# Three pair groups mixed by ScalarE and GpSimd, w2's load behind the first row store, and preparation in nine steps

## The edit

`STEPS` grows from 8 to 9; group 1 starts a tile earlier and group 3 a tile later; the value matmuls and VectorE's `v_of` go from step 6 to 7, and turning k from 7 to 8. w2's load is issued behind the first row store instead of behind the fourth. The scores, mask and state sum of chunk 6 come ahead of the last tile's `up` and `act_out`, and its numerator ahead of the last `down`. For the groups in `ADDED`, ScalarE now makes both products and GpSimd adds them; the first of these groups is weighed between ScalarE's scalings of the attention result. The sums on TensorE have five PSUM banks instead of three. ScalarE's first q and exponential work of group 0 is put earlier.

```diff
-PREP = {1: 4, 2: 12, 3: 20}
+PREP = {1: 3, 2: 12, 3: 21}
-STEPS = 8
+STEPS = 9
...
-        NUM_BANK = [bank[7]] * (IN_LOOP // NUM) + [bank[1], bank[3], bank[7], bank[1]]
+        NUM_BANK = [bank[7]] * (IN_LOOP // NUM) + [bank[2], bank[3], bank[7], bank[1]]
-        SUM_BANK = (bank[2], bank[4], bank[5])
+        SUM_BANK = (bank[4], bank[5], bank[2], bank[0], bank[6])
...
             for g in range(NG):
                 sp.wait_ge(xn_set[g], 4)
                 sp.dma_start(xn_view[:, 4 * g:4 * g + 4, :], xn[:, 4 * g:4 * g + 4, :]).then_inc(xn_stored, 16)
-            sp.dma_start(w2T[:, :, :], w2T_in.rearrange("(c p) n -> p c n", p=P)).then_inc(w2_in, 16)
+                if g == 0:
+                    sp.dma_start(w2T[:, :, :], w2T_in.rearrange("(c p) n -> p c n", p=P)).then_inc(w2_in, 16)
...
# GpSimd, at its end
+            for i, g in enumerate(ADDED):
+                ts = slice(BACK * g, BACK * (g + 1))
+                pool.wait_ge(second_set, BACK * TOP_K * (i + 1))
+                nc.gpsimd.tensor_tensor(y_in[:, ts, 0, :], y_in[:, ts, 0, :], y_in[:, ts, 1, :], ALU.add).then_inc(both_set, 1)
...
# ScalarE, before the loop
             gated(0)
+            q_negated(0)
...
             gained(1)
+            raised(0)
             gated(1)
             act.wait_ge(first_ready, 1)
             nc.scalar.copy(yx[:, YR - 3, D:2 * D], Y_BANK[:, D:2 * D]).then_inc(first_set, 1)
-            q_negated(0)
-            raised(0)
...
# ScalarE, in the tail
+            def weighed(g):
+                act.wait_ge(y_back[g], 16)
+                for t in range(BACK * g, BACK * (g + 1)):
+                    for k in range(TOP_K):
+                        nc.scalar.activation(y_in[:, t, k, :], y_in[:, t, k, :], ACT.Copy, scale=mix[:, t, k:k + 1]).then_inc(second_set, 1)
+
             for h in range(IN_LOOP // NUM, ATTENDED):
                 scale(h, min(NUM * (h + 1), NT))
-            for g in ADDED:
-                act.wait_ge(y_back[g], 16)
-                for t in range(BACK * g, BACK * (g + 1)):
-                    nc.scalar.activation(y_in[:, t, 1, :], y_in[:, t, 1, :], ACT.Copy, scale=mix[:, t, 1:2]).then_inc(second_set, 1)
+                if h == ATTENDED - 3:
+                    weighed(ADDED[0])
+            for g in ADDED[1:]:
+                weighed(g)
...
# VectorE
             for j in range(FULL):
+                if j == FULL - 1:
+                    masked(IN_LOOP)
+                    summed_to(IN_LOOP)
                 act_out(j)
...
-                if step == 6:
+                if step == 7:
                     v_of(g)
...
                 if g in ADDED:
-                    i = ADDED.index(g)
-                    for n, t in enumerate(range(BACK * g, BACK * (g + 1))):
-                        dve.wait_ge(second_set, BACK * i + n + 1)
-                        nc.vector.scalar_tensor_tensor(y_in[:, t, 0, :], y_in[:, t, 0, :], mix[:, t, 0:1], y_in[:, t, 1, :],
-                                                       ALU.mult, ALU.add).then_inc(both_set, 1)
-                    dve.wait_ge(both_set, BACK * (i + 1))
+                    dve.wait_ge(both_set, ADDED.index(g) + 1)
                     nc.vector.tensor_tensor(acc[:, ts, :], acc[:, ts, :], y_in[:, ts, 0, :], ALU.add).then_inc(out_set, 1)
...
# TensorE
-                if step == 6:
+                if step == 7:
                     pe.wait_ge(q_set, g + 1)
                     value_of(g)
-                if step == 7:
+                if step == 8:
                     pe.wait_ge(v_set, g + 1)
                     turn_k(g)
...
             for j in range(FULL):
+                if j == FULL - 1:
+                    pe.wait_ge(turn_set, NG)
+                    scores(IN_LOOP)
                 up(j)
...
-            pe.wait_ge(turn_set, NG)
-            scores(IN_LOOP)
             scores(IN_LOOP + 1)
+            numerator(IN_LOOP)
             down(FULL - 1, e[(FULL - 1) % EB])
...
             for i, g in enumerate(summed):
                 pe.wait_ge(y_back[g], 16)
-                if i > 2:
-                    pe.wait_ge(out_set, LEAVING.index(summed[i - 3]) + 1)
+                if i == 2:
+                    pe.wait_ge(scaled_set, NUM * (IN_LOOP // NUM + 1))
+                    pe.wait_ge(am_set, NT)
+                    pe.wait_ge(state_set, NT - 1)
+                if i > 4:
+                    pe.wait_ge(out_set, LEAVING.index(summed[i - 5]) + 1)
```

More of the change, by code:

```diff
@@ L266, in build @@
         on_pe = [t for g in summed for t in range(BACK * g, BACK * (g + 1))]
-        idle = [j for j in range(3, FULL) if prep_step(j)[1] not in (0, 1, 3, 4, 7)]
-        diagonals = {j: n for n, j in enumerate((idle + [j for j in range(3, FULL) if prep_step(j)[1] in (1, 7)])[:TOP_K * len(on_pe)])}
+        idle = [j for j in range(3, FULL) if prep_step(j)[1] not in (0, 1, 3, 4, 8)]
+        diagonals = {j: n for n, j in enumerate((idle + [j for j in range(3, FULL) if prep_step(j)[1] in (0, 1, 8)])[:TOP_K * len(on_pe)])}
         assert len(diagonals) == TOP_K * len(on_pe)
@@ L520, in _ @@
                     raised(g)
-                if step == 7 or j == 2:
+                if step == 8 or j == 2:
                     turned(g or 0)
@@ L539, in _ @@
                     act.wait_ge(rest_h_ready, i + 1)
-                    nc.scalar.activation(silu[:, 0, :], UP_BANK[1][:, 0:HP], ACT.Tanh, scale=0.5).then_inc(rest_tanh_set, 1)
+                    nc.scalar.activation(silu[:, 0, :], UP_BANK[0][:, 0:HP], ACT.Tanh, scale=0.5).then_inc(rest_tanh_set, 1)
                     act.wait_ge(rest_y_ready, i + 1)
@@ L756, in _ @@
                     dve.wait_ge(rest_tanh_set, i + 1)
-                    nc.vector.scalar_tensor_tensor(silu[:, 0, :], silu[:, 0, :], 1.0, UP_BANK[1][:, 0:HP],
+                    nc.vector.scalar_tensor_tensor(silu[:, 0, :], silu[:, 0, :], 1.0, UP_BANK[0][:, 0:HP],
                                                    ALU.add, ALU.mult).then_inc(rest_silu_set, 1)
                     dve.wait_ge(rest_silu_set, i + 1)
-                    nc.vector.tensor_tensor(hT[:, 0, :], silu[:, 0, :], LIN_BANK[1][:, 0:HP], ALU.mult).then_inc(rest_hT_set, 1)
-            masked(IN_LOOP)
+                    nc.vector.tensor_tensor(hT[:, 0, :], silu[:, 0, :], LIN_BANK[0][:, 0:HP], ALU.mult).then_inc(rest_hT_set, 1)
             for c in range(IN_LOOP, NT):
                 if c + 1 < NT:
-                    summed_to(c)
+                    if c > IN_LOOP:
+                        summed_to(c)
                     masked(c + 1)
@@ L787, in _ @@
                     dve.wait_ge(sum_ready, i + 1)
-                    nc.vector.tensor_tensor(acc[:, ts, :], acc[:, ts, :], SUM_BANK[i % 3][:, 0:BACK * D].rearrange("p (t d) -> p t d", d=D),
+                    nc.vector.tensor_tensor(acc[:, ts, :], acc[:, ts, :], SUM_BANK[i % 5][:, 0:BACK * D].rearrange("p (t d) -> p t d", d=D),
                                             ALU.add).then_inc(out_set, 1)
@@ L1001, in _ @@
                             cs = slice(c * P, (c + 1) * P)
-                            last = nc.tensor.matmul(dst[1][:, cs], wx[:, 0, w, cs], yx[:, j % YR, D:2 * D], start=True, stop=True)
+                            last = nc.tensor.matmul(dst[0][:, cs], wx[:, 0, w, cs], yx[:, j % YR, D:2 * D], start=True, stop=True)
                     last.then_inc(rest_h_ready, 1)
@@ L1011, in _ @@
             for c in range(IN_LOOP, NT):
-                numerator(c)
+                if c > IN_LOOP:
+                    numerator(c)
                 if c + 2 < NT:
@@ L1020, in _ @@
                 pe.wait_ge(y_back[g], 16)
-                if i > 2:
-                    pe.wait_ge(out_set, LEAVING.index(summed[i - 3]) + 1)
+                if i == 2:
[4 more added lines that the diff above has]
+                    pe.wait_ge(out_set, LEAVING.index(summed[i - 5]) + 1)
                 for n in range(BACK):
                     for k in range(TOP_K):
-                        last = nc.tensor.matmul(SUM_BANK[i % 3][:, n * D:(n + 1) * D], diag[:, BACK * g + n, k, :],
+                        last = nc.tensor.matmul(SUM_BANK[i % 5][:, n * D:(n + 1) * D], diag[:, BACK * g + n, k, :],
                                                 y_in[:, BACK * g + n, k, :], start=k == 0, stop=k == 1)
```

## The program it belongs to

```python
xn = _layernorm(x)
x = x + _L0_attn_ref(xn, ...) + _L0_ffn_ref(xn, ...)

# attention, on xn normed again with gain ln_g and bias ln_b
q, k, v = jnp.split(xn @ w_qkv + b_qkv, 3, axis=-1)
k = k * jax.nn.sigmoid(xn @ w_gate + b_gate)
q, k = jax.nn.elu(q) + 1.0, jax.nn.elu(k) + 1.0
attn = jnp.einsum('btd,bsd->bts', q, k) * mask
out_num = jnp.einsum('bts,bsd->btd', attn, v)
out_den = jnp.sum(q * jnp.cumsum(k, axis=1), axis=-1, keepdims=True) + DEN_EPS
return out_num / out_den @ w_proj + b_proj

# experts
scores = jax.nn.softmax(xf @ gate_w.T, axis=-1)
expert_weights, expert_indices = jax.lax.top_k(scores, K)
expert_weights = expert_weights / jnp.sum(expert_weights, axis=-1, keepdims=True)
# for each expert e, on the tokens that chose it:
h = jax.nn.silu(xe @ w1[e].T) * (xe @ w3[e].T)
out = h @ w2[e].T
# then the sum of both results of a token, weighted
```

## Where the time went without the edit

| what | value |
|---|---|
| time, median of 3 runs | 149.16 us (149.06 to 150.61) |
| profiled execution: its time, its span | 147.91 us, 146.2 us |
| busy share PE, PEld, DVE, ACT, POOL | 90%, 81%, 59%, 63%, 63% |
| share of the chain that ended last: PE, DVE, ACT, DMA | 64%, 9%, 9%, 7% |
| w13T load: issued at, lands after | 9.42 us, 9.6 us |
| w2T load: issued at, lands after | 21.66 us, 7.6 us |
| row stores and first nine gathers, issue to landing, least / median / most | 2.2 / 2.5 / 5.5 us |
| GpSimd tensor_scalar 128x128 (L341), four of them | 1.88 us |
| ScalarE weighting 128x128 in the tail (L549), two of them | 0.69 us |
| chunk of attention on TensorE after the loop | four groups of matmuls of 0.22 us in the chain |

### Its profile

One profiled execution on the slowest core, in us unless ns is written; L12 is line 12 of the kernel. 1 busy time (PEld: TensorE's weight loads), 2 busy tenths in 40 slices (PEclk: granted clock), 3 DMA queues, 4 the chain that ended last, 5 costly groups with the idle time before them and its releaser, 6 DMA issues.

```text
span 146.2 us, 3169 instructions
## 1 busy us (share of the span) xinstructions
PE 132.0 (90%) x1030; PEld 117.9 (81%) x1030; DVE 86.7 (59%) x263; ACT 92.6 (63%) x223; POOL 91.6 (63%) x116
## 2 busy tenths in 40 slices
PE   7699599469999999999999899899999999989980
PEld 2597268159998899998889899688999999788970
DVE  1098697409465737745563854473664477666693
ACT  0489596576776668588658757767948787304430
POOL 7705996778888777777777877777743537420000
PEclk9955999999999999999999999999999999999999
DMA  3999859810201111211111111111111010118846
GB/s 97 324 336 397 340 198 231 326 59 18 58 18 54 54 57 39 52 54 58 54 50 61 42 54 54 46 52 50 54 36 39 19 36 20 40 36 247 310 127 185
DMA packets 10432, 16.01 MB, mean 110 GB/s; under 512 B 2000, under 2 KB 6736, under 8 KB 10288
## 3 DMA queue, kind: packets, MB, share of 16 engines
q1 hardware_dynamic: 5776, 9.64, 20.0%
q0 software_dynamic: 2240, 4.59, 10.1%
q10 hardware_dynamic: 2400, 1.57, 3.7%
HBM read 11.41 MB, written 4.39 MB: 108 GB/s over the span
## 4 chain that ended last, share of the span: by engine, by line
PE 64%; DVE 9%; ACT 9%; DMA 7%; issue 4%; POOL 3%; DVEq 1%; ACTq 1%; POOLq 0%
PE bank L932 26%; PE bank L942 13%; DMA acc<-in_x 4%; PE bank L831 3%; DMA xs<-xn_rows,source 3%; PE bank L827 2%; PE bank L824 2%; PE bank L952 2%; PE bank L821 2%; PE bank L963 2%; ACT square L403 2%; PE bank L939 2%; PE bank L966 2%; PE bank L954 2%; PE bank L879 2%
## 5 line engine op out<-in xcount | busy, mean ns | idle before, releaser
L932 PE MATMUL bank<-yx,wx 128*128 128x128 f32 x420 | 52.8, 276 | 0.9 <-issue 0.9
L932 PEld LDWEIGHTS bank<-yx,wx 128*128 128x128 f32 x420 | 49.7, 192 | 1.3 <-issue 1.3
L363 POOL DMA_INDIRECT y_rows<-yx,dest x35 | 35.4, 1012 | 19.3 <-ACT yx L499 12.0
L711 DVE SCALAR_TENSOR_TENSOR silu<-silu,bank 128x384 f32<-128x384 f32 x35 | 19.4, 553 | 39.2 <-ACT silu L493 39.2
L357 POOL DMA_INDIRECT xs<-xn_rows,source x35 | 34.4, 983 | 11.3 <-issue 9.5
L942 PE MATMUL bank<-w2T,hT 128*128 (+1 forms) x210 | 29.6, 277 | 0.2
L466 ACT COPY wx<-w13T 128x704 f32 x35 | 27.0, 774 | 2.3 <-DVE expert L634 1.4
L942 PEld LDWEIGHTS bank<-w2T,hT 128*128 128x128 f32 (+1 forms) x210 | 26.2, 191 | 2.2 <-issue 2.2
L493 ACT ACTIVATE silu<-bank 128x384 f32<-128x384 f32 x35 | 17.2, 491 | 13.9 <-PE bank L932 13.7
L499 ACT COPY yx<-bank 128x256 f32<-128x256 f32 (+1 forms) x35 | 12.8, 365 | 13.3 <-PE bank L942 12.8
L715 DVE TENSOR_TENSOR hT<-silu,bank 128x384 f32<-128x384 f32 x35 | 19.4, 554 | 1.2
(11 more groups left out here) (140 smaller groups left out, 190.3 us busy)
## 6 DMA issues: line engine op xcount, KB each, us to landing
w13T<-in_w13T SPq DMA_DIRECT2D x1, 2816.0 KB, 9.6
early<-y_rows SPq DMA_DIRECT2D x8, 256.0 KB, 6.7
w2T<-in_w2T SPq DMA_DIRECT2D x1, 1536.0 KB, 7.6
acc<-in_x ACTq DMA_DIRECT2D x4, 256.0 KB, 7.6
xn_rows<-xn SPq DMA_DIRECT2D x4, 256.0 KB, 2.6
out<-acc SPq DMA_DIRECT2D x8, 128.0 KB, 2.0
xs<-xn_rows,source POOLq DMA_INDIRECT x35, 2.5
y_rows<-yx,dest POOLq DMA_INDIRECT x35, 2.3
```

The lines of the kernel that those rows point to most:

```text
L363: nc.gpsimd.indirect_dma_start(out=y_rows[:, :], out_offset=bass.IndirectOffsetOnAxis(ap=dest[:, j:j + 1], axis=0), in_=yx[:, j % YR, 0:D] ...
L711: nc.vector.scalar_tensor_tensor(silu[:, j % 2, :], silu[:, j % 2, :], 1.0, UP_BANK[j % 2][:, 0:HP], ALU.add, ALU.mult).then_inc(silu_set, 1)
L932: last = nc.tensor.matmul(dst[j % 2][:, cs], wx[:, j % 2, w, cs], xsT(j), start=True, stop=True)
```

## Measured

New time over old: 1.0125, so slower.

| | before | after |
|---|---|---|
| median of 6 runs | 149.24 us (148.24 to 151.13) | 152.39 us (149.75 to 154.06) |
| ratio | | 1.0125, 95% interval 1.0069 to 1.018 |
| profiled execution: time, span | 147.91, 146.2 us | 153.85, 152.1 us |
| TensorE, VectorE busy | 132.0, 86.7 us | 136.8, 85.3 us |

The kernel became slower.

The account below looks back on a forecast made before the run. TensorE, busy 90% of the span, was taken as the bound, so only its gaps, the start and the tail could give time; -0.3 - 1.7 + 0.8 = -1.2 us gave 148.0 us, range 146.4 to 149.7.

Parts of the forecast that it names:

- The tail's sum of +0.8 us: Tail: +0.6 us for VectorE ending near 144.3 instead of 143.7, +0.2 us for ScalarE possibly holding up the last scaling.
- the mixing costs +0.6 us: Tail: mixing by ScalarE and a 0.9 us GpSimd add lets VectorE end near 144.3 us instead of 143.7.
- the shorter attention round: Tail: one chunk's scores and numerator move ahead of the last expert tile, so the attention chain loses one 0.9 us round.
- -0.3 us at the start: Start: with w2 early, the first gather starts 1.3 us later but takes 1.8 us less; 1 us doubt either way.
- -1.7 us in the loop: Loop: value matmuls at step 7 no longer wait for qT, about 1.2 us; group 3's move perhaps another 0.5 us.

## Afterwards

### Why the prediction was wrong

The forecast was 148.0 us, a gain of 1.2 us made of -0.3 at the start, -1.7 in the loop and +0.8 in the tail. The measured median is 152.39 us, outside the range, and the ratio is 1.0125. Three costs make the kernel slower than before: GpSimd's closing DRAIN (2.7 us in every trace with the change's mixing), a TensorE stall (3.4 us in the executions that have it) and the early load of w2 (about 1 us on average).

**The main cause of the slowdown: GpSimd's closing DRAIN.** The tail was summed up to VectorE's last addition, as if the end followed it by the same 2.5 us as before. But GpSimd ends the program with a DRAIN that lasts 5.8 us behind its last instruction, whatever that was: a scatter, an addition of 256 columns or a memset of one column. Before the change GpSimd's last work was the last scatter, and its DRAIN was over at 135.1 us, of 146.2. The change gives GpSimd three additions in the tail; the DRAIN ended at 151.9 us, while the last store had been seen to land at 149.8. A memset of one column, run as late in the kernel before, made that kernel 3.0 us slower on its own (152.9 against 149.92 us). With the mixing back on VectorE, the changed kernel with more warm-up matmuls went from 149.57 to 147.62 us, from 0.9985 to 0.9888 of the kernel before. The cost stood in the trace of before, in the instructions of the block's end, and the forecast had no term for it. The Trainium skill, in "Perfetto Trace Analysis", section "Per-engine timelines", counts a DRAIN as an instruction of the sequencer alone and says that its profiled time begins behind its semaphore wait. By that the 5.8 us are no wait for a semaphore; in the memset run, in which nothing else was left for GpSimd, the DRAIN was as long.

The DRAIN does not act alone. With w2's load put back behind the row stores and GpSimd's additions kept, the three lowest of eleven runs were faster than the kernel before (148.12 to 148.77 us, ratio 0.9911), while the median of all was 150.97 us. The mixing was put back only together with the warm-up matmuls, not in the changed kernel itself.

**The tail's sum of +0.8 us came out nearly right where the stall is absent, but by luck: two of its steps failed and cancelled.** The step "the mixing costs +0.6 us" had the wrong sign for what it spoke of. GpSimd's addition took 0.72 us instead of the 0.9 estimated, and VectorE, rid of six products, finished sooner. In the changed kernel with more warm-up matmuls, whose trace has no stall, the last addition ended 18.2 us behind the start of the last tile's matmuls (124.82 to 142.98), with the mixing put back 19.5 us, and before the change 20.2 us (123.50 to 143.71). So the mixing saved 1.3 us and the shorter attention round, with what else the change moved, 0.8. The DRAIN took that back: the span ended 5.2 us behind VectorE instead of 2.5. From the last tile's start to the end of the span it took 23.4 us instead of 22.7, so the tail grew by 0.7.

**A stall that no step of the forecast held.** Behind the loop TensorE stood still for 1.88 us between the two halves of one matmul, waiting for nothing that the profile shows, and then had a granted clock of 0.60 on average from 132.3 to 136.6 us. In the profiled execution VectorE's end came 21.6 us behind the last tile's start instead of 18.2, so the stall cost 3.4 us there. Seven tiny matmuls put in more than 95 us earlier removed it from the trace and brought the median from 152.39 to 150.36 us, with no run above 151.92. The stall is not a result of the lower clock at the start: it came with the full clock there when w2's load was put back, and stayed away with the lower clock when the tiny matmuls were put in. That the place of the instructions in TensorE's stream decides fits these runs but was not separated from their timing, and that it is a late instruction fetch is only argued.

**The step "-0.3 us at the start" also failed, with the right mechanism but the wrong sizes.** It said that a queue's transfers end in order, that w2 would be done at 24.5 us and the stores at 26.5, and that the quicker gather would more than make up for that. Its own terms, a start 1.3 us later and a gather 1.8 us shorter, give -0.5 us. w2 landed at 24.5. The last store landed at 27.5, or 26.6 without the 0.9 us by which this execution was late for reasons older than the change; but the gather started only 0.8 us behind that landing, for which there was no term. So it started 2.15 us later instead of 1.3, and took 2.71 us, saving 1.56 instead of 1.8. Net: 0.6 us lost. The Trainium skill, in "DMA: Bandwidth & Descriptors", section "Queues, rings and completion order", says that each engine takes the descriptors of a ring in order; the traces agree, since the last store took 5.44 us behind w2's load.

The forecast also held no term for TensorE's clock. Behind 1.66 us of idle TensorE ahead of the first tile the clock fell to the 1.2 GHz level (granted clock 0.55 on average from 30.4 to 38.0 us): the matmuls of the first two tiles took 2.90 and 2.37 us instead of 1.58 each, and the whole stretch from the first gathered rows to the third tile 7.9 us instead of 5.6 by the chain of waits. With more warm-up matmuls, which left 1.10 us idle, both took 1.58 us again. But the length of this idle stretch does not decide alone: with 1.17 us the kernel before kept the full clock, and a trace of it with its late load and a late memset lost it behind 0.92 us. On average the early load costs about 1 us in all: alone in the kernel before it gave 151.19 us against 150.21 (ratio 1.007), and putting it back in the changed kernel took 1.4 us off the median.

**The step "-1.7 us in the loop" held, roughly.** The value matmuls no longer wait for qT, which gave 0.9 us in two groups rather than about 1.2 in three, and a wait of 0.6 us ahead of the gate matmuls went too. From the third tile to the last it took 1.9 us less, even with one chunk's scores added; the other traces of both kernels differ by 1.2 us.

Together, in the profiled execution, by the chain of waits: the third tile starts at 39.01 instead of 35.29 us (+3.7: 0.9 of it older than the change, 0.6 the queue, 2.2 the clock), the loop takes 1.9 us less, VectorE's end comes 1.4 us later behind the last tile's start, with the stall in it, and the end behind VectorE 2.7 us later. That is 5.9 us, the difference of the spans 152.1 and 146.2. Against the forecast, what this execution lost is at the start and in the stall, since the tail without the stall is near its +0.8.

What stays open: how often the stall strikes in the changed kernel (two of two traces without added matmuls had it, and two clusters of times fit it), by what path the added instructions act, when the clock falls ahead of the first tile, and why the DRAIN takes 5.8 us.

### What to carry to other kernels

Before an engine is given late work, read the instructions with which it closes the program: one whose last job was long ago may hide several microseconds there, and the closing DRAIN that ends last shows which engine holds up the end. A large load set ahead of small transfers in the same queue can delay them: the last row store here took 5.44 us, where the four before took 2.6 in the median. Count from the load's landing, and allow for what TensorE's clock may lose in the wait. When a kernel's runs lie in two clusters, try moving its instructions by a few harmless ones before its parts are judged. And compare a forecast term by term: here a tail forecast at +0.8 us came out at +0.7 with two wrong terms in it.

### What the runs showed of the hardware

- GpSimd's closing DRAIN lasted 5.8 us behind its last instruction in every trace where this was worked out: behind a scatter, a two-input addition of 256 columns (0.72 us), and a memset of one column (0.10 us).
- A TensorE stall of 1.87 to 1.88 us between the two halves of a matmul, in both traces of the changed kernel without added matmuls (as it is, and with w2's load put back), and in none of the three with seven more matmuls ahead of it. In the changed kernel the clock was 0.60 on average in the 4.3 us behind it.
- The granted clock falls at different times in executions of nearly the same program: in slices three and four of the page in the kernel before, in slices nine and ten in the same kernel with one late memset, with 1.58 or 2.90 us for the same twelve matmuls.
